# One unrolled order for four batches: weight unpacking behind attention, feed-forward a batch late, output projection summed in its bank

## The diff under test

The setup phase and the loop over batches are gone; one list of steps holds all four batches. Its steps are placed by slot: a group of four heads has 48 slots, its scores stand in slots 6 to 42 of the group before, and the 16 groups fill slots 0 to 767. The list starts at slot -80 with batch 0's normalization and queries and keys; the 12 weight chunks are unpacked at slots -75 to 18. The multiplication by the scales moves from DVE to POOL. The other batches are normalized and transposed while the batch before is in its third and fourth group. The 782 feed-forward pieces start at slot 44: 42 of them are spread over slots 44 to 205, and from slot 206 each slot has one, so the last stands at slot 945. The output projection of 256 tokens is summed by PE into the bank that holds their feed-forward sum, ahead of one DVE addition. The square root of the normalization (ACT) is now a power on POOL; the small extra instructions for waits in the loop are gone, and ACT alone copies the `up` bank.

```diff
-NI = NU * PAIRS
+NI = UNITS * PAIRS
...
+    pieces = [[] for _ in range(6 * NI + 14)]
...
+        if pair == 0:
+            pieces[max(6 * i - 14, 0)] += [("fill", unit)]
...
+        if pair == 3:
+            pieces[6 * i].append(("res_load", unit))
+        if pair == PAIRS - 1:
+            pieces[6 * i].append(("op_load", unit))
+            pieces[6 * i].append(("bias", unit))
+            pieces[6 * i + LAGS[-1] + 1].append(("project", unit))
+            pieces[6 * i + LAGS[-1] + 2].append(("unit", unit))
     return pieces
...
+    def dequant_at(slot, c):
+        at(slot, ("codes", c))
+        at(slot + 2, ("join", c))
+        at(slot + 5, ("wt", c, 0), ("wt", c, 1))
+        at(slot + 6, ("w_low", c, 0), ("w_low", c, 1))
+    start = -80
+    at(start, ("norm", 0, 0), ("xt", 0, 0, 0), ("xt", 0, 0, 1), ("wa", 0), ("wa", 2), ("xt_low", 0, 0, 0), ("xt_low", 0, 0, 1),
+       ("wa_low", 0), ("wa_low", 2), ("norm", 0, 1))
+    at(start + 1, ("qk", 0, 0), ("xt", 0, 1, 0), *((name, 0, 0) for name in PART_STEPS), ("xt_low", 0, 1, 0))
+    at(start + 2, ("qk", 0, 2), ("xt", 0, 1, 1), *((name, 0, 2) for name in PART_STEPS), ("xt_low", 0, 1, 1))
+    at(start + 3, ("qk", 0, 1), ("qk", 0, 3), *((name, 0, 1) for name in PART_STEPS), *((name, 0, 3) for name in PART_STEPS))
+    at(start + 4, ("stage", 0), ("stage", 1), ("wa", 4), ("wa_low", 4), ("wa", 1), ("wa_low", 1), ("wa", 3), ("wa_low", 3),
+       ("xs_out", 0, 0), ("xs_out", 0, 1))
     for j in range(TT):
...
+    at(start + 5, ("codes", 0), ("join", 0), ("codes", 1), ("join", 1), ("wt", 0, 0), ("wt", 0, 1), ("w_low", 0, 0), ("w_low", 0, 1))
+    for c in range(1, NC):
+        at(DEQUANT_AT[c], ("codes", c + 1), ("join", c + 1)) if c + 1 < NC else None
+        at(DEQUANT_AT[c] + 4, ("wt", c, 0), ("wt", c, 1))
+        at(DEQUANT_AT[c] + 5, ("w_low", c, 0), ("w_low", c, 1))
+    for k, n in enumerate((4, 6, 5, 7)):
+        at(-62 + 8 * k, ("qk", 0, n))
+        parts_at(-62 + 8 * k, 0, n)
+    for G in range(GROUPS):
+        base, b = SLOTS * G, G // NG
+        if G > 1:
+            at(base - SLOTS, ("stage", G))
+        for n in range(SLOTS):
+            at(base - SLOTS + SCORES_FROM + 0.3 + n * (SCORES_TO - SCORES_FROM) / SLOTS, ("scores", G, n // len(CHUNKS), n % len(CHUNKS)))
+        at(base - SLOTS + SCORES_TO, ("maxima", G))
+        at(base - SLOTS + SCORES_TO + 2, ("max_rows", G))
...
+        for t in range(WSTEPS):
+            for h in range(GH):
+                at(base + GH * t + h, ("weights", G, t, h))
+            at(base + GH * t + GH, ("mask", G, t))
+            at(base + GH * t + 2 * GH - 1, ("values", G, t))
+        for half, first in ((0, 5 * GH), (1, 13 * GH)):
             for n, name in enumerate(HEADS_STEPS):
+                at(base + first + n, (name, G, half))
+        if G % NG == 2 and b + 1 < B:
+            nb = b + 1
+            at(base - 30, ("x_load", nb, 0))
+            at(base - 16, ("norm", nb, 0))
+            for k in range(KT):
+                at(base - 3.6 + k, ("xt", nb, 0, k))
+                at(base - 2.8 + k, ("xt_low", nb, 0, k))
+            at(base, ("xs_out", nb, 0))
+            at(base - 1, ("x_load", nb, 1))
+            for k, n in enumerate((0, 2, 4, 6)):
+                at(base + 4 * k, ("qk", nb, n))
+                parts_at(base + 4 * k, nb, n)
+            for j in range(4):
+                at(base + 16 + 2 * j, ("v", nb, j))
+            at(base + 10, ("norm", nb, 1))
+            for k in range(KT):
+                after = SCORES_FROM + 0.3 + (24 + 2 * k) * (SCORES_TO - SCORES_FROM) / SLOTS
+                at(base + after + 0.01, ("xt", nb, 1, k))
+                at(base + after + 0.7, ("xt_low", nb, 1, k))
+            at(base + 28, ("xs_out", nb, 1))
+            for k, n in enumerate((1, 3, 5, 7)):
+                at(base + 28 + 4 * k, ("qk", nb, n))
+                parts_at(base + 28 + 4 * k, nb, n)
+            for j in range(4, TT):
+                at(base + 45 + 2 * (j - 4), ("v", nb, j))
+    pieces = ffn_pieces()
+    for p, piece in enumerate(pieces):
+        first = FFN_FROM + p * (FFN_CLOSE - FFN_FROM) // FFN_OPEN if p < FFN_OPEN else FFN_CLOSE + p - FFN_OPEN
+        at(first + 0.6, *piece)
+    return [s for slot in sorted(slots) for s in slots[slot]]
+SCORES_FROM, SCORES_TO = 6, 42
+DEQUANT_AT = (0, -72, -67, -62, -52, -44, -36, -28, -20, -12, 0, 12)
+FFN_FROM, FFN_OPEN, FFN_CLOSE = 44, 42, 206
...
+                    pool.wait_ge(codes_joined, c + 1)
+                    pool.wait_ge(sc_scaled, 2)
+                    wait(pool, wt_full, 2 * c - 2)
+                    if c == SCRATCH_A:
+                        pool.wait_ge(v_full, max(vring["v", 0, TT - 1], vring["qk", 0, 7]) + 1)
+                        pool.wait_ge(xs_stored, 64)
+                    which, first = (c // 4, (c % 4) * 32) if c < 8 else (2, ((c - 8) // 2) * 64 + (c % 2) * 32)
+                    scale = SC[:, which, first:first + 32].unsqueeze(2).unsqueeze(3).to_broadcast([P, 32, BLK // 2, 2])
+                    bytes_ = code[:, 0, :].bitcast(fp8).rearrange("p (b w c) -> p b w c", b=32, c=4)[:, :, :, 0:2]
+                    nc.gpsimd.tensor_tensor(wf_of(c).rearrange("p (b w c) -> p b w c", b=32, c=2),
+                                            bytes_, scale, ALU.mult).then_inc(wf_ready, 1)
...
+                elif s[0] == "fill":
+                    unit = s[1]
+                    sp.wait_ge(xs_stored, 32 * (unit // 2 + 1))
+                    if unit < 2:
+                        sp.wait_ge(w_lo, NWT)
+                    wait(sp, up_full, PAIRS * (unit - 1))
...
+                elif s[0] == "project":
+                    unit = s[1]
+                    if unit == 0:
+                        pe.wait_ge(wp_loaded, 16)
+                    pe.wait_ge(op_loaded, 16 * NH * (unit + 1))
+                    for tt in range(2):
+                        for k in range(KT):
+                            last = nc.tensor.matmul(acc[:, tt * H:(tt + 1) * H], OP[:, k, tt * P:(tt + 1) * P], WP[:, k, :],
+                                                    start=False, stop=False, skip_group_check=True)
+                    last.then_inc(projected, 1)
...
+                elif s[0] == "unit":
+                    unit = s[1]
+                    dve.wait_ge(biased, unit + 1)
+                    dve.wait_ge(projected, unit + 1)
+                    dve.wait_ge(down_done, PAIRS * (unit + 1))
+                    nc.vector.tensor_tensor(RES[:], acc[:, :].rearrange("p (t h) -> p t h", h=H), RES[:],
+                                            ALU.add).then_inc(summed, 1)
```

More of the change, by code:

```diff
@@ L45, with weight_step, qk_chunk @@
 PASSES = ((0, 0), (0, 1), (1, 0))
+SLOTS = 48
+WSTEPS = 12
+V_SLOTS = 6
+NC = 12
+CW = 512
+SCRATCH_A = 8
+PART_STEPS = ("qk_first", "qk_rest", "qk_second", "qk_third")
+HEADS_STEPS = ("heads_by_token", "heads_sums", "heads_norm", "heads_out")
+LAGS = (2, 3, 4, 5, 6, 7, 8, 10)
+CHUNKS = [(qb, k0, min(k0 + 512, (qb + 1) * P)) for qb in range(TT) for k0 in range(0, (qb + 1) * P, 512)]
+def weight_step(t):
+    half, j = (0, t) if t < 4 else (1, t - 4)
+    diagonal = j >= 4 * half
+    return half, j, P * (j - 4 * half) if diagonal else 0, diagonal
+def qk_chunk(n):
+    return n // 4, (n // 2) % 2, n % 2
 def ffn_pieces():
-    pieces = [[] for _ in range(PIECES)]
+    pieces = [[] for _ in range(6 * NI + 14)]
     for i in range(NI):
+        unit, pair = i // PAIRS, i % PAIRS
+        if pair == 0:
+            pieces[max(6 * i - 14, 0)] += [("fill", unit)]
         for n, step in ((0, ("gate", i, 0)), (1, ("gate", i, 1)), (2, ("up", i, 0)), (3, ("up", i, 1)),
@@ L61, in ffn_pieces @@
     return pieces
 def sequence_steps():
[L70 to L99, removed]
-    for j in range(TT):
-        own[4 * j + 18].append(("bias", j))
@@ L102, in sequence_steps @@
[L102 to L110, removed]
-            for n, name in enumerate(HEADS_STEPS):
[L112 to L168, removed]
-def weight_step(t):
-    half, j = (0, t) if t < 4 else (1, t - 4)
-    diagonal = j >= 4 * half
-    return half, j, P * (j - 4 * half) if diagonal else 0, diagonal
+    slots = {}
@@ new lines, in at, with parts_at @@
+    def at(slot, *steps):
+        slots.setdefault(slot, []).extend(steps)
+    def parts_at(slot, b, n):
+        for m, name in enumerate(PART_STEPS):
+            at(slot + 1 + m, (name, b, n))
+    def dequant_at(slot, c):
[6 more added lines that the diff above has]
+       ("wa_low", 0), ("wa_low", 2), ("norm", 0, 1))
@@ L179, in build, with ordinals @@
     STEPS = sequence_steps()
[L182 to L187, removed]
+    def ordinals(*names):
+        return {s: n for n, s in enumerate(s for s in STEPS if s[0] in names)}
+    vring = ordinals("xt", "qk", "v", "scores", "max_rows")
+    wring = ordinals("weights")
@@ L188, in sb @@
+    qk_nth, v_nth = ordinals("qk"), ordinals("v")
```

(186 more changed lines are left out.)

1066 lines of the change are left out of this document (425 added, 641 removed).

## What the kernel has to compute

```python
xn = layernorm(x)                                   # (4, 1024, 256)
q, k, v = split(xn @ w_attn + b_attn)               # 16 heads of 16
weights = softmax(causal(q @ k.T / 4))              # per head, 1024 x 1024
attn = (weights @ v) @ w_proj + b_proj
Wg, Wu, Wd = (LUT[codes] * scales for each packed weight)   # 2048x256, 2048x256, 256x2048
gate, up = xn @ Wg.T, xn @ Wu.T
ffn = (gelu_tanh(gate) * up) @ Wd.T
out = x + attn + ffn
```

## Baseline

| | us |
|---|---|
| median of 3 runs | 1357.41 (1356.37 to 1360.41) |
| span of the profiled execution | 1353.4 |
| PE busy | 1166.7 (86%) |
| PE weight loads busy (beside PE) | 856.6 (63%) |
| DVE busy | 869.7 (64%) |
| ACT busy | 734.3 (54%) |
| POOL busy | 552.8 (41%) |
| chain that ended last | PE 56%, issue 14%, DVE 8%, DMA 6% |

### Its profile

How to read it: one execution, slowest core, us unless ns; L and a number is a source line. 1 busy time by engine, 2 the same in 40 slices (tenths; PEclk the granted TensorE clock), 3 DMA queues, 4 the chain that set the end, 5 groups by cost and what they waited for, 6 DMA issues and landing times.

```text
span 1353.4 us, 27550 instructions
## 1 busy us (share of the span) xinstructions
PE 1166.7 (86%) x8368; PEld 856.6 (63%) x8368; DVE 869.7 (64%) x2662; ACT 734.3 (54%) x1502; POOL 552.8 (41%) x611
## 2 busy tenths in 40 slices
PE   1233799999999899899999799899998899999997
PEld 1222686576667786576667686566666786676666
DVE  6897497575744497575744497575833587575733
ACT  1222346666674446666674446666673446666673
POOL 4353254434243263434243263434343364434333
PEclk9555899999999999999999999999999999999999
DMA  8344621322011621312011611312011611312011
GB/s 178 111 156 147 200 63 49 92 60 56 25 41 49 183 53 49 92 59 56 25 41 49 186 49 51 100 49 56 25 41 49 201 35 56 95 48 56 25 41 63
DMA packets 87222, 103.42 MB, mean 76 GB/s; under 512 B 13088, under 2 KB 75040, under 8 KB 87072
## 3 DMA queue, kind: packets, MB, share of 16 engines
q1 hardware_dynamic: 72352, 86.86, 22.0%
q10 hardware_dynamic: 14720, 14.68, 3.6%
HBM read 52.89 MB, written 48.24 MB: 75 GB/s over the span
## 4 chain that ended last, share of the span: by engine, by line
PE 56%; issue 14%; DVE 8%; DMA 6%; ACT 2%; POOL 2%; SPq 1%; DVEq 0%; ACTq 0%; POOLq 0%
PE bank L885 17%; PE bank L953 10%; PE bank L939 9%; PE bank L986 9%; PE bank L920 8%; DMA QS<-qk_parts 3%; PE bank L905 2%; DMA QS<-MT 2%; DVE MX L797 1%; DVE A L845 1%; DVE A L856 1%; DVE MX L800 1%; PE bank L912 1%; PE bank L929 1%; POOL A L688 1%
## 5 line engine op out<-in xcount | busy, mean ns | idle before, releaser
L729 ACT ACTIVATE PR<-bank 128x512 f32<-128x512 f32 (+3 forms) x768 | 357.0, 493 | 275.1 <-PE bank L939 270.6
L800 DVE CUSTOM_DVE_ANT_0 junk<-bank,causal 128x128 bf16<-128x128 f32 (+3 forms) x512 | 244.4, 485 | 95.9 <-issue 90.8
L688 POOL TENSOR_TENSOR A<-A,U 128x512 f32<-128x512 f32 x128 | 163.9, 1280 | 337.6 <-DVE A L856 337.6
L920 PE MATMUL bank<-KS,QS 96*128 96x512 bf16 (+3 forms) x768 | 240.2, 336 | 37.1 <-DMA QS<-qk_parts 19.7
L986 PE MATMUL bank<-WD,HI 128*128 128x256 f32 x1024 | 251.2, 312 | 15.9 <-POOL LO L692 15.9
L939 PE MATMUL bank<-QS,KS 99*128 99x512 bf16 (+3 forms) x768 | 242.1, 336 | 8.8 <-DMA QS<-MT 4.6
L885 PE MATMUL bank<-xT,WU 128*128 128x256 f32 x1536 | 247.5, 300 | 0.0
L885 PE MATMUL bank<-xT,WG 128*128 128x256 f32 x1536 | 244.5, 299 | 0.0
L885 PEld LDWEIGHTS bank<-xT,WG 128*128 128x128 f32 x1536 | 205.6, 190 | 24.6 <-issue 18.9
L797 DVE TENSOR_REDUCE MX<-bank 128x1 f32<-128x512 f32 x256 | 176.0, 688 | 69.1 <-PE bank L920 68.0
L885 PEld LDWEIGHTS bank<-xT,WU 128*128 128x128 f32 x1536 | 207.2, 191 | 20.7 <-issue 10.7
(11 more groups left out here) (86 smaller groups left out, 1275.8 us busy)
## 6 DMA issues: line engine op xcount, KB each, us to landing
KS<-qk_parts SPq DMA_DIRECT2D x32, 384.0 KB, 6.4
QS<-qk_parts SPq DMA_DIRECT2D x32, 384.0 KB, 7.2
xn_parts<-XS SPq DMA_DIRECT2D x20, 512.0 KB, 5.6
xT<-xn_parts ACTq DMA_DIRECT2D x20, 512.0 KB, 3.9
head_outputs<-OD SPq DMA_DIRECT2D x32, 256.0 KB, 2.1
qk_parts<-PR SPq DMA_DIRECT2D x16, 384.0 KB, 2.6
qk_parts<-PT SPq DMA_DIRECT2D x16, 384.0 KB, 2.6
X<-in_L_attn_encodings SPq DMA_DIRECT2D x4, 1024.0 KB, 17.4
```

What stands on the lines that cost most here:

```text
L688: nc.gpsimd.tensor_tensor(A[:, i % 2, :], A[:, i % 2, :], U[:], ALU.mult).then_inc(product, 1)
L729: nc.scalar.activation(PR[:, t % 2, h, 0:512 - off], wbank[use % 2][:, 0:512 - off], ACT.Exp, scale=0.25).then_inc(w_free, 1)
L800: nc.vector.tensor_tensor_reduce(out=junk[:, use % 2, 0:w], in0=bank[:, 0:w], in1=causal[:, 512 - w:], scale=1.0, scalar=LOWEST, op0=ALU.a ...
L920: last = nc.tensor.matmul(dst[:, 0:k1 - k0], QS[0:KS_ROWS, g % 2, h, qb * P:(qb + 1) * P], KS[0:KS_ROWS, g % 2, h, k0:k1], start=True, sto ...
```

## Measured

Change in run time: +6.0%.

The change made the kernel slower: 1438.92 us (median of 4 runs, 1431.77 to 1443.1) against 1356.89 us, a ratio of 1.060 (95% interval 1.056 to 1.064). The prediction was 1320 us, with 1282 to 1350.

What follows compares the result with a forecast made beforehand. The prediction took PE to bound the loop, DVE to be near its limit early and ACT's ordered chain to set the late rounds. Four stretches, 120, 205, 828 and 157 plus 10 us, summed to 1320 us, range 1282 to 1350.

Steps and rivals of the forecast that it cites:

- PE bounds the loop before: In the loop of the kernel before, PE is the bound, busy 279.1 of 300 us a batch.
- The sum by slots: Whole kernel after, cut into four stretches of slots from -80 to 946, estimated one by one: 1320 us.
- DVE near its limit: Slots 0 to 206: DVE nearly full, its score readers alone 26 us a group, PE under 90%; 205 us.
- The third term: Slots 206 to 768: about 800 us of PE work, 96.5% busy without the batch boundaries, so 828 us.
- The first: Slots -80 to 0: some 100 us of DVE work, about 20 us waiting for first loads; 120 us.
- the second term: Slots 0 to 206: 4.3 groups of heads with seven feed-forward rounds, estimated at 205 us.
- The end with feed-forward alone: Slots 768 to 946: 30 rounds at ACT's 5.2 us, about 157 us, and 10 for the last output.
- The rival of the prediction: First 286 slots wait on each other's results, 360 us, not at DVE's rate; 1395 us total; chance of slower 0.11.
- Its other two terms: In the rival: mixed stretch stays at the 93% of the loop before, 860 us; tail 175 us.

Runs made afterwards that it cites:

- all three edits: The changed kernel with feed-forward from slot 44, query and key steps 7 slots apart, batches 1 to 3 without statistics and power: 1305.77 us, ratio 0.966.

## Looking back

### Why the prediction was wrong

**The main cause.** The kernel took 1438.92 us against 1356.89 before. Two costs of about equal size made it slower, and together they are larger than what the change saves. One is the late feed-forward. The output projection is summed in the feed-forward's bank and needs all heads of its batch, so only 42 of 782 pieces stand before slot 206 (a slot is one step of the attention; 48 make a group of four heads). With the feed-forward started at once (and the projection fed with other data) the kernel took 1380.75 us instead of 1438.92, and with the second cost taken out of both 1305.77 instead of 1380.8: 58 to 75 us. The other is the preparation of each next batch inside the list, where engines stand still for a store and for the statistics of its normalization (the stalls). With its query and key steps set 7 slots apart instead of 4, and its statistics left out, the kernel took 1380.8 us, again 58 us less (75 with early feed-forward). Easing either one leaves it 2% slower than the kernel before (ratios 1.019 and 1.022); easing both makes it 3.4% faster (0.966). With the early feed-forward and the spacing, and the statistics kept, it was 1345.98 us (0.994). So neither alone is "the" cause of the sign. The kernel before varied by up to 7 us between the sets of runs; by the ratios, each to its own set, the late feed-forward costs 4.0 to 5.5% of the kernel before and the stalls 3.8 to 5.3%. These runs are measures and no finished kernels: the statistics are real work, 20 us of DVE, and the projection does need its heads.

**That PE bounds the loop before at 279 of 300 us a batch: right,** and it held after. In the stretch with all work in it, from 418 to 1265 us, PE was busy 796 of 847 us. The forecast there was 800 of 828: PE's work was right, and the idle time 51 us instead of 28. With the stalls eased it was 787 of 810.

**The sum by slots.** The prediction gave four terms, 1320 us in all. Measured beside them, in the profiled execution of 1430 us:

| stretch | predicted | measured |
|---|---|---|
| slots -80 to 0 | 120 | 150 |
| slots 0 to 206 | 205 | 268 |
| slots 206 to 768 | 828 | 847 |
| slots 768 to 946, and the last output | 167 | 165 |

The step that failed most is the second, "DVE near its limit", 63 us of the 110 missing: slots 0 to 206 were costed as the time of one engine that was to be nearly full. From 150 to 418 us no engine was full: of 268 us PE was busy 203, DVE 164, ACT 124. Each reader of the scores' two banks and of the weights' two banks hands a bank back before PE may fill it again, all in a fixed order, and an engine that stops holds up the others. DVE's score readers took the 26 us a group that the prediction used (243.7 + 175.4 us over 16 groups), so these durations were right and the missing time lay between them. The third term is short by 19 us, by PE's idle time. The first is short by 30 us, and its cause stays open.

**What sat between them.** The single buffer of the query and key parts: ACT stood up to 6.0 us for a store to land, with the exponentials of the batch in progress behind it, 35.7 us in 14 waits from 150 to 1000 us; steps further apart removed that wait, and the kernel took 1412.49 us. The statistics chain: 7.6 us on DVE from 564.34 to 571.94 us, and PE idle for 6.9 us by its end; without the statistics the kernel took 1405.8 us. In the kernel before these statistics sat in the setup, with no attention behind them. Neither was in the sum.

**These stalls are not the 63 us.** With both eased (the work of the statistics gone too) and the feed-forward as late as in the change, slots 0 to 206 took 255 us instead of 268, and slots 206 to 768 took 810 instead of 847. So they cost 13 us in the term that missed most, and 37 us in the next, which without them would have been under its forecast of 828. The other 50 us of the second term stay open: no run isolates them. What PE waited for from 150 to 418 us in the kernel after (line, waited for: us, times, longest; L849 writes the scores' banks and the two MX lines are their readers, L863 writes the weights' banks, L806 is feed-forward):

```profile
PE bank L849 <- DVE MX L737: 22.6, 19, 6.2
PE bank L863 <- DMA QS<-MT: 13.4, 4, 4.4
PE bank L849 <- DVE MX L733: 10.3, 26, 1.0
PE bank L806 <- DMA xT<-xn_parts: 6.5, 1, 6.5
PE bank L863 <- ACT PR L608: 5.9, 11, 1.7
```

With the stalls eased, the first fell to 7.0 us. The second stayed at 13.5. Once a group, the row maxima go by DMA (QS<-MT) into the queries before the first weights; that wait is 3.4 us each time here and 1.1 us each in the 11 waits from 418 to 1265 us, where feed-forward stands in the list beside it. That the feed-forward fills it is a reading, not tested.

**The clock.** The granted clock was 0.70 in the first 150 us and 0.89 in the next 268, and after a gap of 6.9 us six products took 1.28 us that take 0.71 us elsewhere. PE's busy time rose by 36.1 us for the same 8368 products and was back to 1168.8 us with all three edits, at a granted clock of 0.948 over the span (0.931 in the kernel after, 0.951 before). How much of the 36.1 us is the clock is not shown: without the statistics alone PE was busy 1203.5 us, and with both stalls eased 1194.1 us at 0.944.

**The first 150 us.** The unpacking was to hide behind attention's start in 120 us. Slot 0 came at 150 us, when the loop before also had its setup behind it; in the list a group's scores had been done by then. DVE was busy 89 of these 150 us. The chain shows one packed load waiting its turn on SP behind the stores of the first batch and landing at 60.6 us. PE also waited 17.2 us in four times for the scaled weights from POOL, and ACT 17.7 us in three times for stores of parts. No run isolated this stretch: in every one PE had done 241 to 243 products by 150 us, so what holds it is only read from the trace.

**The end with feed-forward alone: right.** The round was forecast at 5.2 us from two tanh starts in the kernel before, and is 5.34. PE is 83% busy there, 136.4 of 165 us. The prediction had this loss in its sum; what it did not do is set the loss against the early stretch. Twenty rounds moved from the end to a stretch where PE had room saved about 110 us (the end fell from 165 to 54 us), 5.5 us each, and cost there 55 us, 2.8 us each.

**The rival of the prediction.** It named a slower end by waits in the first 286 slots, at 360 us, and gave it 1395 us with 0.11 for the slower side. The mechanism was right and still too small: those slots took 418 us. Its other two terms, 860 and 175 us, were a little too large (847 and 165). Counting it as unlikely was the mistake, since the list put a DMA round trip and a chain of small links in the order of the two engines that empty PE's banks.

### What to carry to other kernels

When one list feeds all engines in order, cost a stretch by its hand-offs too and not by the busiest engine alone: look for every step that waits for a DMA or for another engine's small chain, and ask what stands behind it in the same engine's order. Before work is postponed so that a result can be summed in place, compare what a piece costs at the end, alone, with what it costs where PE has gaps; here 5.5 us against 2.8. A setup phase that looks idle may be hiding chains that cost more inside the loop, so moving it in needs its own buffers and its own slack.

### What the runs showed of the hardware

The last transfer of the same store of parts, 128 KB, took 2.72 us from issue to landing when the store came alone and 5.61 us when four loads of the next heads, 384 KB each, were issued just ahead of it and a fill of xT, 512 KB, just behind it, on the same queue. The stalls cost 58 us with PE under-fed and 75 us with PE fuller, a difference that is clear of the 7 us by which the kernel before varied. A likely reading, not tested, is that a wait costs more where there is more work that it holds up.
